# A transformer layer on one core: row copies on GpSimd, second-layer weight pieces later, query products in two passes, no dense products held back

## The chip, the cores and the metric

The kernel runs on one core of a Trainium2 chip. The core has five engines that run side by side and meet at semaphores: TensorE (matrix products, PE in the profile; its weight loads are PEld), VectorE (DVE), ScalarE (ACT), GpSimd (POOL) and SyncE (SP, which here only starts DMAs). TensorE writes to the accumulators (PSUM), which VectorE and ScalarE read; the other memory on the core is SBUF. The metric is the device time of one execution in microseconds, lower is better.

## What is computed

Four batches of 512 tokens, 256 wide. Each token is embedded as a softmax over four bases, goes through one attention layer with 16 heads of 16 columns (causal, after a layer norm), and then through a mixture of experts: a router picks two of four experts per token.

```python
h = _L0_tok_ref(x, 2, coeff_weight, base_embed_weight, lang_bias)     # coeff softmax @ bases
h = h + _L0_attn_ref(_layernorm(h), w_qkv, w_proj)
h = h + _L0_ffn_ref(_layernorm(h), rW1, rb1, rW2, rb2, We1, be1, We2, be2)

# inside _L0_ffn_ref
rh = gelu(x @ rW1 + rb1);  router_probs = softmax(rh @ rW2 + rb2)
expert_weights, expert_indices = top_k(router_probs, 2)
for e in range(E):                      # E = 4
    xi = x * token_mask[..., e:e + 1]
    h = gelu(xi @ We1[e] + be1[e])      # 256 -> 1024
    out = out + (h @ We2[e] + be2[e]) * combine_w[..., e:e + 1]
```

## The kernel before

Since a token is a mix of four bases, keys, queries and values of a head are products of small matrices; the kernel never forms the 256-wide rows. A token's row after attention is a list `Z` of 68 numbers (16 heads x 4 bases and the 4 coefficients), and the weight matrices of the router and the experts' first layers are folded with the bases to 68 rows (`fold`).

**Precision.** A product of full precision is made either from fp32 operands, which TensorE takes in several passes (two matmul instructions in the trace), or from operands in a rounded format (F32R), of which one pass suffices. Where F32R is used, a number is split into a rounded high part and the rest as a low part, and the parts are multiplied separately and summed.

**The order.** One list, written by `step_order()`, is walked by every engine; each takes the items that concern it, in that order, so an item that waits holds up all that stands behind it on its engine. The list comes from the times in `AT` (by name) and `AT1` (by name and batch): an item's time is 40 times the batch (or 20 times the unit) plus its offset, and the items are sorted by it. The times are only sorting keys.

**Start.** The bases are transposed (`BcT`), multiplied with the weights (`QKV`), and from the results come `M`, `Arep` (the matrix that makes queries of keys, two heads' groups wide) and `McT`. While TensorE waits in this phase it runs products whose result nobody reads: `FILL` names, for an item, how many stand before it.

**Attention.** It runs in eight units of eight heads (two per batch). `KT` transposes the keys of a batch and ScalarE copies them to `KTs`; `variants` (GpSimd) makes four masked copies of them; `QA` multiplies `Arep` with `KTs` (512 columns, L817). A unit then has ten `S` steps (score products on TensorE, a row maximum over 1024 columns on VectorE, L1435), a `max` step that ends the unit's maxima (L1444 to L1452), a `shift`, twelve `T` steps (scores again, transposed, on TensorE; exp on ScalarE, L1113; the causal mask on GpSimd, L618) and eight `PV` steps (L937), which wait for the masks. S steps of a unit stand among the T steps of the unit before. After a batch's last PV come `Zs` (copy), `ZT` and `ZF` (transpositions), `H2` (a product for the norm, L831), `rstd2` (GpSimd, the inverse root), `zab` (VectorE, five operations L1484 to L1493: `Z` times the inverse root, the rounded high part, two copies of its halves and the low part, all into `rows`) and `ZA` (two transpositions of `rows` per batch).

**Weight pieces.** `w2` items split the second-layer weights of an expert into high and low parts on VectorE, two operations of 512 columns for each of four pieces (`w2_piece`, L1285 and L1286). The pieces of expert 0 (the dense one) and 1 are placed in attention.

**Router and dense expert.** 16 `up` products of the router with gelu, `logits`, then `route` and `places` give each token's place in its experts' lists. The first expert in the order is computed densely over three batches here (24 steps `up`, `split`, `down`; `down` is twelve matmuls, `dense_down`), the fourth batch at the very end. In this stage GpSimd writes the token rows to the experts' lists with 32 indirect DMAs (L631). `combine` adds the dense result of a batch to the sum.

**Other experts.** For each of three experts a loop over tiles of 256 tokens: rows are loaded, transposed (L994), `up` in eight steps (L1009), gelu (L1168), split (L1574, L1576), `down` (L1020), and an indirect DMA that adds. In the first tile of the first of these experts, two folds (for the fourth expert, L702) and the last two dense `down`s are put between the `up`s: `HELD = 2`.

## Time and profile before

| | |
|---|---|
| median of 3 runs | 406.56 us (406.09 to 410.69) |
| profiled execution | 407.55 us |
| its span, first to last instruction | 405.7 us |
| mean granted TensorE clock | 0.97 of 2.4 GHz |
| busy, share of the span | PE 91%, PEld 65%, DVE 67%, ACT 50%, POOL 44% |

The profile is of one execution. Busy shares are means over stages with different limits, so the reading goes by stretches. PE's busy time contains matmuls whose ends are modelled.

### The profile page before, as it was taken

What the parts mean: (1) busy time and instruction counts of PE and PEld (TensorE: products, weight loads), DVE (VectorE), ACT (ScalarE), POOL (GpSimd) and SP (SyncE); (2) the same over time, 40 slices, a digit from 0 to 9 for tenths busy, and PEclk for the clock granted to TensorE, in tenths of its full rate; (3) what the DMA queues carried; (4) which work ended last, traced back from release to release, by engine and by line L of the source; (5) the groups of instructions that cost most, each with busy time, mean ns of one, the idle gap of its engine ahead of it and who ended that gap; (6) DMA issues with size and microseconds to landing.
All of it is one profiled execution on the core that took longest, in us unless ns stands there. A gap on an engine that the chain in (4) does not pass through costs nothing.

```text
span 405.7 us, 8301 instructions
## 1 busy us (share of the span) xinstructions
PE 368.7 (91%) x3008; PEld 265.2 (65%) x3008; DVE 272.1 (67%) x548; ACT 201.5 (50%) x329; POOL 176.5 (44%) x297
## 2 busy tenths in 40 slices
PE   6978789888999999999899999996999999999892
PEld 4752354444544454554546699985699999999892
DVE  7348989999998789863236969741654554595451
ACT  1011245656566655678765444442455555555340
POOL 7556426445254425336100177772053335434340
PEclk9599969999999999999999999998999999999997
DMA  4641465800000000000200053217364333432227
GB/s 107 229 141 28 136 224 189 271 6 3 2 2 2 0 2 2 2 2 2 103 0 2 2 171 132 97 47 149 93 174 59 47 60 53 59 38 33 27 27 258
DMA packets 30042, 30.22 MB, mean 74 GB/s; under 512 B 12169, under 2 KB 26399, under 8 KB 29448
## 3 DMA queue, kind: packets, MB, share of 16 engines
q1 hardware_dynamic: 23728, 21.31, 17.3%
q0 software_dynamic: 5840, 6.62, 9.2%
q10 hardware_dynamic: 440, 1.85, 1.6%
q8 instruction: 21, 0.34, 0.3%
q14 instruction: 13, 0.11, 0.1%
HBM read 14.55 MB, written 15.86 MB: 75 GB/s over the span
## 4 chain that ended last, share of the span: by engine, by line
PE 52%; DVE 19%; issue 10%; POOL 6%; ACT 4%; DMA 4%; POOLq 1%; ACTq 1%; DVEq 0%
PE psT L1020 13%; DVE maxp L1435 9%; PE psV L937 7%; POOL expert_rows L631 6%; PE psS L1009 5%; PE psM L684 3%; PE psT L908 3%; PE psV L702 3%; DMA stream<-Yo,ids 2%; PE psS L957 2%; PE psT L749 2%; PE psT L872 2%; PE psM L817 2%; PE psS L908 1%; PE psT L866 1%
## 5 line engine op out<-in xcount | busy, mean ns | idle before, releaser
L618 POOL TENSOR_SCALAR_AFFINE_SELECT PQ<-PQ 128x256 f32<-128x256 f32 x128 | 51.5, 416 | 79.6 <-ACT PQ L1113 79.1
L1020 PE MATMUL psT<-W,hs 128*128 128x256 f32 x528 | 75.8, 283 | 0.0
L1113 ACT ACTIVATE PQ<-psT 128x1024 f32<-128x1024 f32 x64 | 54.8, 864 | 29.2 <-PE psT L908 29.0
L1020 PEld LDWEIGHTS psT<-W,hs 128*128 128x128 f32 x528 | 68.2, 189 | 0.4
L1435 DVE TENSOR_REDUCE maxp<-psT 128x8 f32<-128x1024 f32 x53 | 64.3, 1219 | 5.3 <-PE psT L872 5.0
L1168 ACT ACTIVATE h<-psS,b1e 128x256 f32<-128x256 f32 x88 | 41.4, 474 | 40.4 <-PE psS L1009 40.4
L1574 DVE CAST hs<-h 128x512 fp32r<-128x512 f32 x44 | 18.8, 426 | 46.1 <-ACT h L1168 46.1
L937 PE MATMUL psV<-PQ,Vst 128*32 128x256 f32 (+3 forms) x512 | 47.1, 444 | 0.0
L661 POOL DMA_INDIRECT stream<-Yo,ids x22 | 38.9, 1770 | 12.0 <-POOL ids L657 8.7
L737 PE MATMUL psT<-W,hl 128*128 128x256 f32 x128 | 38.8, 304 | 0.3 <-DVE LG L1502 0.3
L631 POOL DMA_INDIRECT expert_rows<-rows,dest_i x32 | 31.7, 990 | 13.8 <-issue 13.8
L1089 ACT ACTIVATE h<-psS,b1e 128x512 f32<-128x512 f32 x32 | 21.8, 688 | 31.4 <-PE psS L716 22.9
L1009 PE MATMUL psS<-Xt,W 102*128 102x256 f32 x176 | 34.7, 292 | 2.3 <-ACT Xt L1157 2.0
L739 PE MATMUL psT<-W,hl 128*128 128x256 f32 x128 | 36.6, 286 | 0.0
L740 PE MATMUL psT<-W,hl 128*128 128x256 f32 x128 | 36.5, 285 | 0.0
L1113 ACT ACTIVATE PQ<-psS 128x1024 f32<-128x1024 f32 (+1 forms) x32 | 29.3, 917 | 12.2 <-PE psS L908 12.2
L1435 DVE TENSOR_REDUCE maxp<-psS 128x8 f32<-128x1024 f32 x27 | 32.9, 1218 | 3.5 <-PE psS L872 3.2
L908 PEld LDWEIGHTS psT<-RQ,UK 64*128 64x128 f32 x162 | 14.8, 186 | 25.8 <-issue 10.6
L1576 DVE TENSOR_TENSOR hs<-h,hs 128x512 fp32r<-128x512 f32 x44 | 30.5, 693 | 1.5
L908 PE MATMUL psT<-RQ,UK 64*128 64x256 f32 (+2 forms) x162 | 29.2, 391 | 2.3 <-DVE maxp L1435 2.3
L1009 PEld LDWEIGHTS psS<-Xt,W 102*128 102x128 f32 x176 | 26.5, 192 | 4.9 <-issue 3.1
L1303 DVE CAST hl<-h 128x512 fp32r<-128x512 f32 x32 | 14.5, 453 | 21.7 <-ACT h L1089 20.2
(232 smaller groups left out, 655.3 us busy)
## 6 DMA issues: line engine op xcount, KB each, us to landing
raw<-in_L_ffn_We SPq DMA_DIRECT2D x7, 1024.0 KB, 9.1
expert_rows<-pad SPq DMA_DIRECT2D x6, 832.0 KB, 10.6
tile_rows<-expert_rows SPq DMA_DIRECT2D x11, 204.0 KB, 2.6
out<-stream SPq DMA_DIRECT2D x3, 512.0 KB, 6.4
stream<-acc SPq DMA_DIRECT2D x2, 512.0 KB, 5.3
stream<-acc POOLq DMA_DIRECT2D x2, 512.0 KB, 5.8
raw<-in_L_ffn_We ACTq DMA_DIRECT2D x1, 1024.0 KB, 5.8
W<-W SPq DMA_DIRECT2D x3, 272.0 KB
```

The lines of the kernel that those rows point to most:

```text
L618: nc.gpsimd.affine_select(out=d, in_=d, compare_op=ALU.is_ge, fill=0.0, base=0, pattern=[[0, 2], [1, P]], channel_multiplier=-1).then_inc( ...
L631: pool.indirect_dma_start(X, bass.IndirectOffsetOnAxis(ap=dest_i[:, k, t:t + 1], axis=0), rows[:, t, :], None, bounds_check=(E - 1) * TOK - 1,
L661: pool.indirect_dma_start(stream, bass.IndirectOffsetOnAxis(ap=ids[:, k:k + 1], axis=0), Yo[e % 2][:, k, :], None, bounds_check=m + (TOK + ...
L737: mm(o, hi[:, c0:c0 + P], w[:, 0, b, :], start=(b == 0 and t % 2 == 0), stop=False, skip_group_check=True)
L739: mm(o, hi[:, c0:c0 + P], w[:, 1, b, :], start=False, stop=False, skip_group_check=True)
L908: return mm(pair[:, i, c0:c1], UK[b % 2][r, side, P * kb:P * (kb + 1)], RQ2[g][r, q0:SEQ], start=True, stop=True, skip_group_check=True)
L937: last = mm(psV[32 * j:32 * j + 32, P * kb:SEQ], Vst[b % 2][:, kb, 32 * r:32 * r + 32], PQ[q % 2][:, j, c0:c1], start=(r == 0 and kb == 0) ...
L1009: done = mm(psS[:, b % 2, 0:TS], W1[W1_OF[e]][0:ZR, a, b, :], Xt[0:ZR, a, :], start=(a == 0), stop=(a == 1))
L1020: done = mm(o, hs[:, b, x, P * k:P * (k + 1)], W2[W2_OF[e]][:, w, b, :], start=(b == 0 and k == 0 and n == 0), stop=(b == EB - 1 and n == ...
L1113: A(PQ[q % 2][:, j:j + 2, c0:c1], pair_of(item)[:, :, 0:c1 - c0], ACT.Exp).then_inc(exp_done, 1)
L1168: A(hbuf[b // 2 % 2][:, TS * (b % 2):TS * (b % 2 + 1)], psS[:, b % 2, 0:TS], ACT.Gelu, bias=b1e[:, TURN[e], b:b + 1]).then_inc(s_gelu[e], 1)
L1435: v.tensor_reduce(dst, src, AX.X, ALU.max).then_inc(max_done, 1)
```

## The change

Four things. (1) `zab` is no longer an item of VectorE: GpSimd does its five operations right behind `rstd2` of the batch. (2) The times of the `w2` pieces of experts 0 and 1 are moved from 50.94 and 70.91 to 148.32 and 165. (3) `Arep` is kept as a high and a low part in F32R (one more VectorE operation), `KTs` is written in F32R, and `QA` becomes two matmuls of one pass each instead of one fp32 matmul. (4) The two dense `down`s and the `combine` of the third batch stand in the order with the others, not in the first tile. Beside these, some times differ, so that among others `QA` of batch 0's second unit, the row transpositions `ZA` and the `combine`s change places with neighbours and one `up` goes ahead of `places`; three items have other numbers of fill products and two new ones have some. Late fill products write another accumulator and wait for the first five folds.

```diff
--- before.py
+++ after.py
...
 LAST_C = BATCH - 1
-HELD = 2
 XR = 2 * ZR + E
...
-AT = dict(BcT=-66.85, QKV=-65.26, Arep=-54.83, gather1=-61.98, gather2=25.02, gather3=-18.61, more_consts=-13.48,
-          M=-55.58, McT=-53.5, fold00=3.5, fold10=6.5, fold11=9, fold20=12, fold21=16.23, w20=50.94, soft=-45.98,
-          mix=-44.11, CT=-42.29, H0=-19.85, H1=-31.08, rstd=-25.83, keys=-21.91, KT=-23.79, variants=11.48,
-          QA0=-5.09, QA1=7.73, values=7.73, max=20.38, shift=23.99, T=26.0, PV=38.57, PVstep=2.1, Zs=78.89, ZT=61.52,
-          ZF=69.82, H20=54.86, H21=92.43, rstd2=86.65, zab=92.42, ZA0=127.41, ZA1=101.28, up=199.37, upc=9.03,
-          ups=2.17, logits=10.18, LT=13.52, ex=236.31, down=2.75, comb=2.67, route=3.91, FZ0=5.93, FZ1=10.16,
-          FZ2=17.39, FZ3=21.51, FZs=1.09, fold30=4.04, fold31=5.89, w21=70.91, w22=9.3, w2s=4.48, places=4.94)
+AT = dict(BcT=-66.85, QKV=-65.62, Arep=-54.83, gather1=-61.98, gather2=25.62, gather3=-18.61, more_consts=-13.48,
+          M=-55.58, McT=-53.5, fold00=3.5, fold10=6.5, fold11=8.84, fold20=13.35, fold21=16.23, w20=148.32,
+          soft=-45.98, mix=-44.11, CT=-42.29, H0=-19.85, H1=-31.08, rstd=-25.83, keys=-21.91, KT=-23.79,
+          variants=11.48, QA0=-5.65, QA1=7.73, values=7.73, max=20.38, shift=23.99, T=26.0, PV=38.57, PVstep=2.1,
+          Zs=78.89, ZT=61.52, ZF=69.82, H20=54.86, H21=92.43, rstd2=86.65, zab=92.42, ZA0=140.49, ZA1=101.28,
+          up=199.37, upc=9.03, ups=2.17, logits=10.18, LT=13.52, ex=236.31, down=2.75, comb=1.84, route=3.91,
+          FZ0=5.93, FZ1=10.16, FZ2=17.39, FZ3=21.51, FZs=1.09, fold30=4.04, fold31=5.89, w21=165, w22=9.3, w2s=4.48,
+          places=5.08)
...
-       ('QA0', 2): -11.58, ('values', 2): 10.49, ('QA1', 2): 12.62, ('Zs', 2): 75.57, ('ZT', 2): 77.67,
-       ('ZF', 2): 80.84, ('H20', 2): 93.04, ('rstd2', 2): 93.84, ('H21', 2): 95.62, ('zab', 2): 106.85,
-       ('ZA0', 2): 107.37, ('ZA1', 2): 116.67, ('soft', 3): -50.71, ('mix', 3): -31.17, ('rstd', 3): -30.74,
+       ('H0', 2): -25.86, ('H1', 2): -23.99, ('keys', 2): -21.16, ('KT', 2): -18.84, ('variants', 2): -14.52,
+       ('QA0', 2): -11.58, ('values', 2): 7.25, ('QA1', 2): 12.62, ('Zs', 2): 75.57, ('ZT', 2): 77.67,
+       ('ZF', 2): 80.84, ('H20', 2): 93.04, ('rstd2', 2): 93.84, ('H21', 2): 95.62, ('ZA0', 2): 104.13,
+       ('zab', 2): 106.85, ('ZA1', 2): 107.2, ('soft', 3): -67.13, ('mix', 3): -31.17, ('rstd', 3): -30.74,
...
         put(a("Zs"), "Zs", b), put(a("ZT"), "ZT", b), put(a("ZF"), "ZF", b), put(a("H20"), "H2", b)
-        put(a("rstd2"), "rstd2", b), put(a("zab"), "zab", b)
+        put(a("rstd2"), "rstd2", b)
         put(a("ZA0"), "ZA", b, 0), put(a("ZA1"), "ZA", b, 1)
...
@@ -137,9 +137,8 @@
     t0, n = A["ex"], LAST_C * EB
     for j in range(n):
         put(t0 + j, "up", RB * BATCH + j), put(t0 + j + 0.1, "split", j)
-        if j < n - HELD:
-            put(t0 + j + A["down"], "down", j)
-        if j % EB == EB - 1 and j < n - 1:
+        put(t0 + j + A["down"], "down", j)
+        if j % EB == EB - 1:
             put(t0 + j + A["comb"], "combine", j // EB)
     put(t0 + A["route"], "route"), put(t0 + A["places"], "places")
...
-FILL = {('BcT',): 19, ('QKV',): 8, ('Arep',): 2, ('KT', 0): 8, ('QA', 0, 0): 8, ('S', 0, 0): 12, ('M',): 14,
-        ('McT',): 5, ('G',): 7}
+FILL = {('BcT',): 19, ('QKV',): 8, ('Arep',): 2, ('KT', 0): 8, ('QA', 0, 0): 8, ('S', 0, 0): 11, ('M',): 16,
+        ('McT',): 7, ('G',): 7, ('S', 1, 0): 2, ('S', 1, 6): 1}
...
-    KTs = place("KTs", [P, SEQ])
+    KTs = place("KTs", [P, SEQ], F32R)
...
+    Arep = place("Arep", [P, 2, 2, P], F32R)
-    Arep = place("Arep", [P, 2, P])
...
                     if b:
                         pool.wait_ge(zab_ready, b)
                     inverse_root(rstd2, sq2[:, :], 1.0 / D).then_inc(rstd2_ready, 1)
+                    pool.wait_ge(rstd2_ready, b + 1)
+                    half = ZF // 2
+                    if b == 0:
+                        pool.wait_ge(w1_filled[0], 48)
+                    r = rows[:, TB * b:TB * (b + 1), :]
+                    link(g.tensor_tensor(Zr[:, :, :], Z[:, TB * b:TB * (b + 1), 0:ZF],
+                                         rstd2[:, 1, :].rearrange("p (t o) -> p t o", o=1).broadcast_to([P, TB, ZF]), ALU.mult))
+                    link(g.tensor_copy(r[:, :, 0:ZF].bitcast(F32R), Zr[:, :, :]))
+                    g.tensor_copy(r[:, :, ZF:ZR], r[:, :, 0:half])
+                    g.tensor_copy(r[:, :, ZR + ZF:2 * ZR], r[:, :, half:ZF])
+                    g.tensor_tensor(r[:, :, ZR:ZR + ZF], Zr[:, :, :], r[:, :, 0:ZF], ALU.subtract).then_inc(zab_ready, 1)
                 elif kind == "variants":
 
...
-                        nc.gpsimd.tensor_scalar(UK[b % 2][:, s, 0:SEQ], KTs[:, :], side_mask[:, s:s + 1], 1.0,
+                        nc.gpsimd.tensor_scalar(UK[b % 2][:, s, 0:SEQ], KTs[:, :].bitcast(F32), side_mask[:, s:s + 1], 1.0,
                                                 ALU.mult, ALU.mult).then_inc(keys_ready, 1)
...
 
-            def fill(n):
-
+            def fill(item):
+
+                n = FILL.get(item, 0)
+                late = order.index(item) >= order.index(("S", 0, 2))
+                if n and late:
+                    pe.wait_ge(fold_read, folds_first)
+                bank = psV if late else psT[:, 3, :]
                 for _ in range(n):
-                    mm(psT[:, 3, 0:FILL_N], ones_b[:, :], ones_b[:, :].rearrange("p (o c) -> p o c", o=1).broadcast_to(
+                    mm(bank[:, 0:FILL_N], ones_b[:, :], ones_b[:, :].rearrange("p (o c) -> p o c", o=1).broadcast_to(
                         [P, FILL_N // P, P]), start=True, stop=True, skip_group_check=True)
 
             pe.wait_ge(consts, 1)
             for item in order:
                 kind = item[0]
-                fill(FILL.get(item, 0))
+                fill(item)
                 if kind in MISC:
                     misc_begin(item)
...
                 elif kind == "QA":
-                    mm(psM[:, :], Arep[:, item[2], :], KTs[:, :], start=True, stop=True).then_inc(misc_written, 1)
+                    mm(psM[:, :], Arep[:, item[2], 0, :], KTs[:, :], start=True, stop=False)
+                    mm(psM[:, :], Arep[:, item[2], 1, :], KTs[:, :], start=False, stop=True).then_inc(misc_written, 1)
...
 
                             fold(FOLD_AT[new[0], b])
-                        if new and new[1] is FIRST and new[0] == 1 and b in (1, 3):
-                            dense_down(D_TAIL - HELD + b // 2)
                     if old and b + 2 < EB:
...
                 elif kind == "Arep":
                     misc_wait(item)
-                    v.tensor_copy(Arep[:, :, :], psM4[:, 0:2, :]).then_inc(misc_read, 1)
+                    link(v.tensor_copy(Arep[:, :, 0, :], psM4[:, 0:2, :]))
+                    v.tensor_tensor(Arep[:, :, 1, :], psM4[:, 0:2, :], Arep[:, :, 0, :].bitcast(F32), ALU.subtract
+                                    ).then_inc(misc_read, 1)
...
                     v.tensor_reduce(sq2[:, :], quad2[:, :, :], AX.X, ALU.add).then_inc(quad2_ready, 1)
-                elif kind == "zab":
-                    b = item[1]
-                    dve.wait_ge(rstd2_ready, b + 1)
-                    link(v.tensor_tensor(Zr[:, :, :], Z[:, TB * b:TB * (b + 1), 0:ZF],
-                                         bc(rstd2[:, 1, :].rearrange("p (t o) -> p t o", o=1), [P, TB, ZF]), ALU.mult))
-                    half = ZF // 2
-                    if b == 0:
-                        dve.wait_ge(w1_filled[0], 48)
-                    r = rows[:, TB * b:TB * (b + 1), :]
-                    link(v.tensor_copy(r[:, :, 0:ZF].bitcast(F32R), Zr[:, :, :]))
-                    v.tensor_copy(r[:, :, ZF:ZR], r[:, :, 0:half])
-                    v.tensor_copy(r[:, :, ZR + ZF:2 * ZR], r[:, :, half:ZF])
-                    v.tensor_tensor(r[:, :, ZR:ZR + ZF], Zr[:, :, :], r[:, :, 0:ZF], ALU.subtract
-                                    ).then_inc(zab_ready, 1)
                 elif kind == "w2":
...
                     if i is FIRST and (e, b) in FOLD_AT:
                         fold_lo(FOLD_AT[e, b])
-                    if i is FIRST and e == 1 and b == 5:
-                        combine(LAST_C - 1)
```

## Rows read from the trace of the kernel before

**Rows 1.** The page: chain that ended last by engine, and one costly group.
```profile
PE 52%; DVE 19%; issue 10%; POOL 6%; ACT 4%; DMA 4%; POOLq 1%; ACTq 1%; DVEq 0%
...
L1168 ACT ACTIVATE h<-psS,b1e 128x256 f32<-128x256 f32 x88 | 41.4, 474 | 40.4 <-PE psS L1009 40.4
```

**Rows 2.** VectorE's timeline: start us, duration us, engine, line, operation.
```profile
120.00 0.67 DVE L1484 TENSOR_TENSOR Zr<-Z,rstd 128x272 f32<-128x272 f32 x1
...
121.89 1.21 DVE L1435 TENSOR_REDUCE maxp<-psT 128x8 f32<-128x1024 f32 x1
...
179.91 0.22 DVE L1452 TENSOR_TENSOR mexp<-nm,mexp 128x32 f32<-128x32 f32 x1
```

**Rows 3.** Windows: length; busy us (count) of PE, PEld, DVE, ACT, POOL; granted clock; DMA.
```profile
51.17:67.60 16.43, 15.01 (x124) 8.58 (x124) 14.61 (x21) 9.03 (x12) 7.31 (x16) 0.83 0.61 204
67.60:127.24 59.64, 54.51 (x556) 27.83 (x557) 58.20 (x107) 35.85 (x46) 26.91 (x59) 1.00 0.20 62
127.24:163.47 36.23, 35.70 (x368) 18.56 (x368) 31.46 (x49) 22.76 (x30) 16.33 (x37) 1.00 0.01 2
163.47:179.91 16.44, 15.93 (x176) 8.41 (x176) 13.36 (x22) 11.26 (x15) 6.33 (x16) 1.00 0.01 2
179.91:196.10 16.19, 16.19 (x171) 7.78 (x171) 4.04 (x9) 13.37 (x18) 9.08 (x22) 1.00 0.16 58
```

**Rows 4.** TensorE's timeline around the first expert tile.
```profile
273.19 0.28 PE L739 MATMUL psT<-W,hl 128*128 128x256 f32 x1
273.32 0.28 PE L740 MATMUL psT<-W,hl 128*128 128x256 f32 x1
277.09 0.62 PE L994 MATMUL psM<-ident,tile_rows 128*102 128x128 f32 x4 [3.50 <-DMA tile_rows<-expert_rows]
...
279.15 0.41 PE L737 MATMUL psT<-W,hl 128*128 128x256 f32 x1
...
281.71 0.84 PE L1009 MATMUL psS<-Xt,W 102*128 102x256 f32 x4
...
284.28 1.88 PE L702 MATMUL psV<-raw,McT 128*68 128x512 f32 x4
...
289.33 0.60 PE L994 MATMUL psM<-ident,tile_rows 128*102 128x128 f32 x4
```

**Rows 5.** Groups of VectorE by shape: count | busy us, mean ns | idle before.
```profile
L1286 DVE TENSOR_TENSOR W<-raw,W 128x512 fp32r<-128x512 f32 x16 | 11.6, 726 | 0.5
L1285 DVE CAST W<-raw 128x512 fp32r<-128x512 f32 x16 | 8.1, 506 | 0.0
...
L1352 DVE COPY Arep<-psM 128x256 f32<-128x256 f32 x1 | 0.4, 414 | 0.0
```

**Rows 6.** Chain that ended last, in order of time: start us, us, what.
```profile
15.44 3.01 PE psT L749 x14
...
131.13 1.06 PE psM L817 x2
...
147.80 1.04 PE psM L831 x8
...
172.57 0.57 PE psM L684 x4
...
196.39 0.91 PE psS L957 x4
```

**Rows 7.** A group of GpSimd by shape.
```profile
L609 POOL TENSOR_SCALAR UK<-KTs,side_mask 128x512 fp32r<-128x512 f32 x16 | 11.4, 727 | 3.8 <-ACT KTs L1070 3.8
```

**Rows 8.** GpSimd's timeline at the end of attention.
```profile
189.75 2.11 POOL L618 TENSOR_SCALAR_AFFINE_SELECT PQ<-PQ 128x256 f32<-128x256 f32 x5
...
193.47 1.14 POOL L618 TENSOR_SCALAR_AFFINE_SELECT PQ<-PQ 128x256 f32<-128x256 f32 x3 [0.51 <-ACT PQ L1113]
```

**Rows 9.** TensorE's timeline at the end of attention.
```profile
193.45 2.36 PE L937 MATMUL psV<-PQ,Vst 128*32 128x512 f32 x32
```

**Rows 10.** Windows of 2 us in the first expert tile, columns as in rows 3.
```profile
280.00:282.00 2.00, 2.00 (x11) 2.00 (x11) 1.01 (x2) 0.00 (x0) 0.00 (x0) 0.50 1.13 290
```

4 lines of the change are left out of this document (2 added, 2 removed), and 13 rows, old and new, of the table AT1.

## The prediction

> **What bounds the kernel now.** I read the page's chain of waits first: TensorE and VectorE share most of it, the rest is scattered [rows 1]. Such a mean hides stages, so I cut the span where each attention unit (eight heads of one batch) ends its row maxima; the cuts are the L1452 rows in VectorE's timeline, of which there are eight, one per unit, and the last stands in [rows 2]. The table of windows gives the busy time between the cuts [rows 3]. The reader is to see three regimes. From 67.60 to 127.24 us, three units, VectorE is busy 58.20 of 59.64 us: it sets the pace. From 127.24 to 163.47 TensorE is busy 35.70 of 36.23 and VectorE 31.46: TensorE sets it, with VectorE close. In the unit to 179.91 and the tail to 196.10 TensorE is full and VectorE has room (13.36 of 16.44, 4.04 of 16.19). So VectorE work is dear before 127 and nearly free after 163, and that is where the weight pieces are moved. After the router comes a stage in which GpSimd scatters rows to the experts and TensorE works on the dense expert; TensorE ends first and is idle for 3.50 us before the first expert tile, until that tile's rows have landed [rows 4].
>
> **Weight pieces (w2).** Eight pieces, each a cast of 506 ns and a subtraction of 726 [rows 5]: 8 x 1.23 = 9.9 us of VectorE. By the order lists of both versions all eight stand before 127 now; afterwards three come before the last unit's maximum and five after it. **Row copies (zab).** For batch 0 they hold VectorE from 120.00 to 121.89: 1.89 us [rows 2], also in the first regime. So VectorE's need there falls from 58.20 to 46.5. What is late next is TensorE. Its floor I take from the unit where it sets the pace: 16.44 us [rows 3], in which three transpositions stand beside the unit's own work, at 0.57 each [rows 6], so 14.7 for a bare unit. Three units are 44.2, to which the order adds five transpositions (2.9), one H2 (1.04) and three query products. A query product is 1.06 now, two fp32 matmuls of 512 columns; four products of that width in the rounded format took 0.91 together, so the two passes should take 0.46 [rows 6], three of them 1.4. Floor: 49.5. How close can it come? In the second regime the same account gives 2 x 14.7 + four transpositions 2.3 + H2 1.04 + two query products 2.1 = 34.9 against 36.23 measured, 0.65 lost per unit; with VectorE nearer to TensorE I allow 1.0: 52.5. Against 59.64 that is **-7.0** (bounds: -9.5 with hardly any loss; -4 if the busy 54.51 of TensorE is mostly need, less the query products).
>
> **The same edits elsewhere.** Second regime: two query products save 1.2, the copies of batch 1 leave VectorE, where only part was felt: **-1.4** (-2.2 to -0.5). Last unit: three pieces, 3.7 us, come into 3.1 us of idle VectorE: **+0.6** (0 to +1.8). The five later pieces lie in the tail, where VectorE is idle for 12 us: nothing, unless one of them stands in front of a transposition's copy.
>
> **What the copies cost GpSimd.** The trace shows no wide two-input operation there. A one-input one of 512 columns takes 727 ns [rows 7], 1.4 ns a column. The three one-input copies (272, 136 and 136 columns) are then 0.8; the two two-input ones of 272 columns are 0.4 each at that rate and 0.8 each at half of it. That is 1.6 to 2.4, above it with links up to 3.5; I take 2.4, since five operations each also have a start. The order puts them behind rstd2, and the masks queue behind them on GpSimd: PV waits for masks. Their wait for the router weights' copies (batch 0) was met long before, when SyncE sent those; no DMA is moved. For batch 2 this is the end of attention: five masks start at 189.75 and the last three at 193.47, ending at 194.61 [rows 8], while the last 32 PV matmuls run from 193.45 to 195.81 [rows 9]. 2.4 us later, the five end at 194.3 and the four after them at 195.8; only the last PV step (a quarter of the 2.36) needs the last, so it ends near 196.5: **+0.7** (0 to +2). For batches 0 and 1 GpSimd is busy less than half of the time [rows 3] and catches the delay up between masks: **+0.5** together (0 to +2). For batch 3 the router needs the copies only behind its ninth product, and they start when VectorE's would have: nothing.
>
> The Trainium skill, GPSIMD Engine Reference, section Engine selection, advises against this edit: it puts elementwise work on VectorE and gives GpSimd about twice the time for two-input operations and line rate for one input. Scaled from its section Elementwise — side-by-side cycle accounting (4497 ns for 2048 columns), the page gives as an estimate 0.60 us for each two-input operation, 2.0 in all, and the sum would be better by 0.4 us at the end of attention; no row here shows such an operation.
>
> **Start.** The query products of batch 0 (both) and the first of batch 1 save 0.6 each. Against them the Arep split adds one operation like the copy of 414 ns [rows 5] in VectorE's way to the keys, and two more fill products stand before M: 14 took 3.01 us [rows 6], so 0.43. Two and one fills at S(1,0) and S(1,6), one fewer at S(0,0), and the two before McT lie beside waits; the new wait for the first five folds is met, since these stand ahead of S(1,0) in TensorE's order. In the unit to 67.60 VectorE is at 14.61 of 16.43, so not all of it is gained: **-0.8** (+0.6 to -1.6). That unit also runs at a granted clock of 0.83 [rows 3]; if the new fills kept the clock up, about 1.5 more.
>
> **Router.** The second row transposition of batch 2 now goes before the last PV step instead of in front of the router: one transposition, **-0.6** (-1 to 0). The places product is moved one `up` later; it waited for `chosen` anyway.
>
> **No held products.** Two dense products and the combine leave the first tile. There they took TensorE from 279.15 to about 281.7, at half clock (the granted clock of 280 to 282 is 0.50 [rows 10]: 1.2 instead of 2.4 GHz, after the 3.50 us of idleness), and then, at full clock, for 12 x 0.13 = 1.6 us (the step from 273.19 to 273.32): 4.1 us, of which some lay beside the gelus [rows 4]. They go to where TensorE is idle: the last dense product ends near 273.6, two more at 1.6 us are 3.1, so 276.7, before the tile's 277.09 [rows 4]. Combine is then early too. Without them I step through the first tile: two `up`s before 279.15 as now, eight gelus of 474 ns [rows 1] in pairs that wait for VectorE's splits, so that the sixth `up` is through some 2.2 us later and the first of the tile's two folds starts near 281.4. It takes 1.88 [rows 4], its two copies on ScalarE and VectorE some 1.2 by an estimate from operations of that width, and the second fold 1.9: the next tile's transposition comes near 286.3 instead of 289.33 [rows 4], -3.0. Some of it can go: if dense work ends later than 277 (combines 0 and 1 now stand before splits), or if the clock is low under both folds, 1.9 more each. **-2.6** (-3.4 to +0.4). The tiles behind run as before, and the end of the kernel is not touched.
>
> **Sum.** -7.0 - 1.4 + 0.6 + 0.7 + 0.5 - 0.8 - 0.6 - 2.6 = -10.6. The profiled execution took 407.55 us (span 405.7 and 1.85 around it), 0.99 above the median 406.56. So 397.0 in its terms, 396.0 against the median. About 2% (8.1 us, so below 398.4) is what a measurement here can tell from no change.
>
> **Rivals.**
> *TensorE is already nearly the bound.* For it: its busy share is 91% even where VectorE is full. If 54.51 us is true need, only 5.1 and the query products' 1.8 can come back, and two nearly equal engines that change places lose part of it again: 4 in all. Against it: ends of matmuls are modelled, and the bare unit says 14.7. With -4 in place of -7.0, and -1.6 in place of -2.6 for a first tile that waits for late dense work, the sum is -6.6: 400 us.
> *More than forecast.* The clock of the unit to 67.60 holds (-1.5), the mask delays are caught up (-1.2), the units run at TensorE's floor with 0.5 lost (-1.5): 392 us.
> *GpSimd becomes the bound (slower).* The copies take X us in GpSimd's queue. Three times masks and hence PV, and once the router, come late by all that is beyond VectorE's 1.89 and GpSimd's own gaps, together taken as 2.2: 4(X - 2.2). In the sum it stands at 1.2, so it eats the other 11.8 from X = 5.2 on and makes the kernel slower by over 2% from X = 7.2; at X = 7.5 the time is about 416 us. For it: no row bounds two-input work from above. Against it: 5.2 would be over three times the one-input rate in every operation.
> *The change doesn't do what it says.* The pieces may be moved only in the list and still fall before the last maximum, with VectorE late; three do, and their price, at most 1.8 (396.0 + 1.2 = 397.2), is in the range.
>
> **How the numbers follow.** Forecast 0.50 (393.5 to 398.5), TensorE bound 0.30 (398 to 403), more 0.13 (389 to 393.5), GpSimd bound 0.07 (from 403 up); the pieces' place has no chance of its own. Likeliest: 396.0. The range 390.5 to 402.5 leaves out the ends of the last three cases. Faster by over 2%: the forecast nearly whole and "more", 0.60; slower by over 2%: half of the GpSimd case, 0.04; within 2%: the rest, 0.36.
>
> **What would show it.** The stretch that is 59.64 long becomes about 52.5, with TensorE busy over 95% and VectorE under 92%; the eight pieces stand after the seventh unit's maximum; query products take about 0.46; GpSimd's five operations about 2.4 us a batch with no PV stalled by more than 1 us before the last; TensorE has no idle time over 2 us before the first tile, which lasts about 9.5 us from transposition to transposition instead of 12.24. The prediction is wrong if the stretch stays above 56, if GpSimd's copies take over 5 us, or if the first tile doesn't shorten.

## The result, and the profile after

The changed kernel takes 403.0 us (median of 4 runs, 402.54 to 403.74); the kernel before, on the same chip, 407.81 (4 runs). The ratio is 0.9867, 95% interval 0.9825 to 0.991: 1.3% less time, clear of the interval but within the 2% that the forecast named as the least a measurement can tell; -10.6 us (2.6%) was forecast. Of the 7.0 us between the forecast's 396.0 and 403.0, 1.25 come from the median of before (406.56 then, 407.81 here); the other 5.75 are what the change gained less than forecast (4.81 instead of 10.56). Of a kernel's runs, only those near its fastest are in the ratio, so it can differ a little from that of the medians. Two later groups of runs of the unaltered changed kernel gave 403.56 us (12 runs, ratio 0.9919, 0.9875 to 0.9963) and 401.09 (6 runs, 0.9839, 0.9791 to 0.9887).

The chain of the changed kernel by engine hardly moves [rows 1]:

```profile
PE 54%; DVE 18%; issue 9%; POOL 8%; ACT 4%; DMA 3%; POOLq 1%; ACTq 0%; DVEq 0%
```

So I cut both spans at the same events: the first maximum on VectorE, the ends of the units' maxima, the first router product, the first and the last scatter, the first and the second tile's transpositions, the last `ids`, the last sum, the end. The two profiled executions differ by 4.1 us of span (405.7 and 401.6), and the table says where; the last column is what the prediction had.

| stretch | before, us | after, us | change | forecast |
|---|---|---|---|---|
| start and first two units | 67.60 | 65.61 | -1.99 | -0.8 |
| units three to five | 59.64 | 54.51 | -5.13 | -7.0 |
| units six and seven | 36.23 | 36.36 | +0.13 | -1.4 |
| last unit | 16.44 | 17.86 | +1.42 | +0.6 |
| to the first router product | 16.23 | 17.14 | +0.91 | +0.7 - 0.6 |
| to the first scatter | 35.58 | 35.48 | -0.10 | 0 |
| first to last of 32 scatters | 41.12 | 42.16 | +1.04 | 0 |
| to the first tile's transpositions | 4.25 | 4.27 | +0.02 | 0 |
| first tile | 12.24 | 10.86 | -1.38 | -2.6 |
| other tiles, to the last `ids` | 98.01 | 97.55 | -0.46 | 0 |
| to the last sum | 13.14 | 13.33 | +0.19 | 0 |
| to the end (last stores) | 5.22 | 6.47 | +1.25 | 0 |

(The forecast's +0.5 for the masks of batches 0 and 1 belongs to units five to seven.) The windows of the changed kernel, columns as in [rows 3], second unit first, then units three to five, six and seven, the last, the tail of attention, and all from the third unit on:

```profile
49.73:65.61 15.88, 13.99 (x125) 8.24 (x125) 14.27 (x21) 9.09 (x12) 7.36 (x16) 0.89 0.63 209
65.61:120.12 54.51, 52.56 (x553) 27.75 (x550) 48.42 (x86) 35.66 (x46) 27.70 (x64) 1.00 0.22 68
120.12:156.48 36.36, 35.64 (x376) 19.03 (x372) 30.64 (x45) 23.63 (x31) 18.50 (x43) 1.00 0.01 2
156.48:174.34 17.86, 16.77 (x180) 8.52 (x178) 16.06 (x28) 11.98 (x16) 7.65 (x16) 1.00 0.01 2
174.34:191.48 17.14, 15.90 (x166) 7.37 (x159) 7.27 (x14) 12.93 (x17) 12.20 (x27) 1.00 0.14 44
65.61:191.48 125.87, 120.88 (x1261) 62.66 (x1259) 102.39 (x171) 84.20 (x107) 66.05 (x149) 1.00 0.12 36
```

Units three to five, where VectorE filled 98% [rows 3], now have it at 89% and TensorE at 96%: the bound has changed hands. In the last unit VectorE went from 13.36 to 16.06 us and TensorE is idle for 1.09. The same stretch of before as one window, from the third unit to the first router product:

```profile
67.60:196.14 128.54, 122.36 (x1260) 62.63 (x1259) 107.07 (x186) 83.28 (x107) 58.65 (x134) 1.00 0.12 37
```

Over all of it, TensorE lost 1.48 us of busy time and 1.19 of its 6.18 us of idleness, 2.67 together. This one row had said ahead of the change that no more than 6.18 and the saved products were to be had.

Three of the steps, in the changed kernel. GpSimd's timeline for batch 2: five copies from 184.50 to 186.95, 2.45 us, and nine masks that had queued:

```profile
184.50 0.64 POOL L606 TENSOR_TENSOR Zr<-Z,rstd 128x272 f32<-128x272 f32 x1
185.21 0.41 POOL L608 CAST rows<-Zr 128x272 fp32r<-128x272 f32 x1
185.68 0.30 POOL L609 COPY rows<-rows 128x136 f32<-128x136 f32 x1
185.92 0.30 POOL L610 COPY rows<-rows 128x136 f32<-128x136 f32 x1
186.19 0.76 POOL L611 TENSOR_TENSOR rows<-Zr,rows 128x272 f32<-128x272 f32 x1
186.90 3.33 POOL L628 TENSOR_SCALAR_AFFINE_SELECT PQ<-PQ 128x256 f32<-128x256 f32 x9
```

TensorE's timeline, a query product in two passes, which steps the next instruction from 124.01 to 124.68, by 0.67 us; then the end of attention; then the first expert tile:

```profile
124.01 0.51 PE L832 MATMUL psM<-KTs,Arep 128*128 128x512 f32 x1
124.36 0.40 PE L833 MATMUL psM<-KTs,Arep 128*128 128x512 f32 x1
124.68 0.56 PE L924 MATMUL psT<-RQ,UK 64*128 64x256 f32 x4
...
187.09 0.62 PE L694 MATMUL psM<-ident,rows 128*102 128x128 f32 x4 [0.90 <-POOL rows L611]
...
273.39 0.62 PE L1010 MATMUL psM<-ident,tile_rows 128*102 128x128 f32 x4 [1.32 <-DMA tile_rows<-expert_rows]
...
277.79 3.29 PE L712 MATMUL psV<-raw,McT 128*68 128x512 f32 x4
...
282.48 1.93 PE L712 MATMUL psV<-raw,McT 128*68 128x512 f32 x4 [0.93 <-DVE flo L1285]
```

At 187.09 TensorE has waited 0.90 us for GpSimd's copies; the end of attention of before had no such wait (busy 16.19 of 16.19 us in the last row of [rows 3]). The first fold takes 3.29 us where the second takes 1.93: a window of 2 us under it shows TensorE busy throughout at a granted clock of 0.50, that is 1.2 instead of 2.4 GHz, as the held products had in [rows 10].

```profile
278.00:280.00 2.00, 2.00 (x3) 0.50 (x3) 1.45 (x3) 0.47 (x1) 0.00 (x0) 0.50 1.12 345
```

### The profile page after: what moved, and what is told of

It reads as the page before. It is cut to its first block, busy times and chain, and to the rows that moved or that the text cites. A ratio compares the mean times of both kernels' runs of the same rounds, so it can differ in the third digit from the quotient of the medians.

```text
span 401.6 us, 8314 instructions
## 1 busy us (share of the span) xinstructions
PE 366.3 (91%) x3014; PEld 262.5 (65%) x3014; DVE 266.8 (66%) x529; ACT 202.3 (50%) x329; POOL 187.1 (47%) x317
## 3 DMA queue, kind: packets, MB, share of 16 engines
q10 hardware_dynamic: 440, 1.85, 1.4%
## 4 chain that ended last, share of the span: by engine, by line
PE 54%; DVE 18%; issue 9%; POOL 8%; ACT 4%; DMA 3%; POOLq 1%; ACTq 0%; DVEq 0%
PE psT L1036 15%; DVE maxp L1451 8%; PE psV L953 6%; POOL expert_rows L641 6%; PE psS L1025 6%; PE psT L924 4%; PE psM L694 3%; PE psV L712 2%; PE psT L888 2%; PE psT L764 2%; PE psS L973 2%; PE psT L882 2%; PE psS L924 2%; PE psM L1010 1%; DMA stream<-Yo,ids 1%
## 5 line engine op out<-in xcount | busy, mean ns | idle before, releaser
L747 PE MATMUL psT<-W,hl 128*128 128x256 f32 x128 | 38.6, 302 | 0.7 <-DVE hl L1318 0.4
L641 POOL DMA_INDIRECT expert_rows<-rows,dest_i x32 | 32.7, 1022 | 13.8 <-issue 13.8
L749 PE MATMUL psT<-W,hl 128*128 128x256 f32 x128 | 36.0, 281 | 0.0
L750 PE MATMUL psT<-W,hl 128*128 128x256 f32 x128 | 36.0, 281 | 0.0
L924 PEld LDWEIGHTS psT<-RQ,UK 64*128 64x128 f32 x162 | 14.7, 185 | 24.7 <-issue 12.2
## 6 DMA issues: line engine op xcount, KB each, us to landing
expert_rows<-pad SPq DMA_DIRECT2D x6, 832.0 KB, 10.6
```

The lines of the kernel that those rows point to most:

```text
L641: pool.indirect_dma_start(X, bass.IndirectOffsetOnAxis(ap=dest_i[:, k, t:t + 1], axis=0), rows[:, t, :], None, bounds_check=(E - 1) * TOK - 1,
L747: mm(o, hi[:, c0:c0 + P], w[:, 0, b, :], start=(b == 0 and t % 2 == 0), stop=False, skip_group_check=True)
L749: mm(o, hi[:, c0:c0 + P], w[:, 1, b, :], start=False, stop=False, skip_group_check=True)
L924: return mm(pair[:, i, c0:c1], UK[b % 2][r, side, P * kb:P * (kb + 1)], RQ2[g][r, q0:SEQ], start=True, stop=True, skip_group_check=True)
```

## The experiments

**How they are read.** The theories. A: once VectorE is relieved, TensorE sets the pace of attention, with a need above the forecast's floor; a halved clock in the first tile and the new places of pieces and copies take the rest. B, the rival: the moved work itself, on GpSimd and in VectorE's new places, gives the gain back. Totals can't tell half a microsecond here: the first maximum comes between 25.9 and 31.7 us in the profiles of these kernels, and the last stores take 4.3 to 6.8. The stretches between repeat: units three to five took 54.5 to 54.8 us in all fourteen profiles with the changed kernel's pieces, copies and products up to there. So each run is read by its stretches, against those of after_again, a second profile of the changed kernel; the ratio, to runs of before on the same chip in the same group of runs, stands beside them.

| run | units 3 to 5 | 6, 7 | last | tail | 32 scatters | first tile | ratio to before (95%) |
|---|---|---|---|---|---|---|---|
| before | 59.64 | 36.23 | 16.44 | 16.23 | 41.12 | 12.24 | 1 |
| changed kernel | 54.51 | 36.36 | 17.86 | 17.14 | 42.16 | 10.86 | 0.9867 (0.9825 to 0.991) |
| after_again | 54.72 | 36.29 | 17.86 | 17.14 | 42.23 | 10.73 | 0.9919 (0.9875 to 0.9963) |
| undo_pieces | 60.33 | 36.22 | 16.04 | 16.94 | 42.20 | 10.89 | 0.9951 (0.9928 to 0.9975) |
| undo_copies | 55.06 | 36.84 | 17.88 | 16.99 | 42.22 | 10.57 | 0.9909 (0.9876 to 0.9941) |
| undo_query | 55.54 | 37.22 | 17.87 | 17.17 | 42.17 | 10.74 | 0.9937 (0.9906 to 0.9969) |
| undo_held | 54.80 | 36.29 | 17.86 | 17.17 | 42.20 | 13.01 | 0.9927 (0.9893 to 0.9961) |
| only_pieces (on before) | 56.34 | 36.22 | 18.29 | 15.94 | 41.88 | 13.06 | 0.9982 (0.994 to 1.0023) |
| one_pass | 54.07 | 35.84 | 17.86 | 17.15 | 42.20 | 11.58 | 0.9818 (0.9771 to 0.9865) |
| late_pieces | 54.76 | 36.29 | 16.02 | 18.53 | 42.17 | 11.55 | 0.9969 (0.9923 to 1.0016) |
| spread_pieces | 54.76 | 36.32 | 16.00 | 17.43 | 42.16 | 10.89 | 0.9871 (0.9802 to 0.9941) |
| za_back | 54.77 | 36.29 | 17.87 | 17.54 | 42.17 | 11.49 | 0.9938 (0.9896 to 0.998) |
| keep_clock | 54.80 | 36.29 | 17.86 | 17.15 | 42.19 | 9.18 | 0.988 (0.9801 to 0.9958) |
| fill_back | 54.78 | 36.29 | 17.88 | 17.14 | 42.19 | 10.88 | 0.9919 (0.9872 to 0.9966) |
| sched_back | 54.74 | 36.22 | 17.86 | 17.15 | 41.90 | 10.81 | 0.9794 (0.9751 to 0.9836) |
| best2 | 54.77 | 36.23 | 16.01 | 17.84 | 42.20 | 9.18 | 0.9799 (0.9745 to 0.9853) |
| best3 | 54.55 | 36.35 | 16.02 | 17.45 | 42.18 | 9.18 | 0.9787 (0.9736 to 0.9838) |
| best4 | 54.74 | 36.31 | 16.03 | 16.95 | 41.98 | 9.19 | 0.9767 (0.9727 to 0.9806) |
| pair_changed | 54.75 | 36.29 | 17.86 | 17.13 | 42.21 | 10.59 | 0.9839 (0.9791 to 0.9887) |
| pair_best3 | 54.54 | 36.35 | 16.01 | 17.44 | 42.16 | 9.18 | 0.9762 (0.9729 to 0.9795) |

> The changed kernel unaltered, beside the next three on the same chip. Both theories: 403 us within the spread (402 to 405), and the stretch from the end of the first unit's maxima to the first router product 141.7 us as in its first trace, while the start before it may differ by up to 3 us from run to run, as it did between the four runs before this one (47.4 to 53.1 us).

It came so: 126.01 us from the third unit to the router, beside 125.87 in the first profile.

**Each part undone.** The pieces where they were (406.26 us, 12 runs):

```diff
-w20=148.32 ... w21=165
+w20=50.94 ... w21=70.91
```

> The changed kernel with one part undone: the eight second-layer weight pieces stand in VectorE's order where they stood before (from the third to the fifth attention unit). Theory A (TensorE sets the pace of nearly every unit after the change, and its need there is higher than the forecast's floor): VectorE is busy 48.4 of the 54.5 us of units three to five in the changed kernel; 9.9 us more make 58.3, so these units need about 59.5, +5.0, and the eighth unit gives back its +1.4: about +3.6, 406.6 us. Theory B (the pieces cost nearly as much where they are now as where they were, by standing in front of row maxima): less than +1.5, below 404.5 us.

Units three to five: +5.61; the last unit -1.82, the tail -0.20. From the third unit to the first router product 129.53 us against 126.01: +3.52. That is A's sense and size. But not all of the 5.61 is VectorE's: in this profile the granted clock fell inside the fourth unit, after TensorE had waited 0.35 and 0.96 us for row maxima, and the unit took 21.08 us at a mean clock of 0.92, where before, which has the same pieces there, took 20.18 at 1.00. The two rows, undo_pieces and before:

```profile
83.54:104.62 21.08, 19.31 (x188) 9.74 (x189) 19.88 (x32) 12.38 (x15) 9.31 (x20) 0.92 0.01 2
87.11:107.29 20.18, 18.13 (x188) 9.04 (x190) 19.90 (x34) 12.32 (x17) 10.45 (x21) 1.00 0.01 2
```

With some 0.9 of it the clock, each of the 9.9 us of VectorE's work cost 0.48 to 0.57 us in these units.

The copies on VectorE, for batch 1 at the time that before has for them (404.54 us, 7 runs):

```diff
-('zab', 1): 75.88
+('zab', 1): 94.93
...
-        put(a("rstd2"), "rstd2", b)
+        put(a("rstd2"), "rstd2", b), put(a("zab"), "zab", b)
...
-                    link(g.tensor_copy(r[:, :, 0:ZF].bitcast(F32R), Zr[:, :, :]))
...
+                    link(v.tensor_copy(r[:, :, 0:ZF].bitcast(F32R), Zr[:, :, :]))
```

> The changed kernel with one part undone: the normed row copies are made by VectorE again. Theory A (TensorE sets the pace): 1.9 us more of VectorE in a unit where VectorE is busy 17.5 of 19.4, and in two where it has room: +0.5 us (0 to +1.2), and the masks are on time at the end of attention, -0.7: in all within 1 us of 403.0. Theory B (the copies on GpSimd hold up masks and so the PV products, and that is where the gain went): the fifth to seventh unit and the end of attention become shorter by 1.5 us or more, below 401.5 us.

+0.34 in units three to five, +0.55 in six and seven, -0.15 in the tail: 0.76 in all (126.77) for three times 1.89 us on VectorE. Nothing became shorter by 1.5, so B's version of it falls: the copies are better on GpSimd, and a microsecond taken from VectorE is worth little here, 0.13 net of what the same copies cost on GpSimd.

Query products as one fp32 product (405.98 us, 12 runs):

```diff
-                    mm(psM[:, :], Arep[:, item[2], 0, :], KTs[:, :], start=True, stop=False)
-                    mm(psM[:, :], Arep[:, item[2], 1, :], KTs[:, :], start=False, stop=True).then_inc(misc_written, 1)
+                    mm(psM[:, :], Arep[:, item[2], :], KTs[:, :], start=True, stop=True).then_inc(misc_written, 1)
```

> The changed kernel with one part undone: query products are one fp32 product each again, without the split of Arep. In the two traces a product steps the next instruction by 1.05 us in one fp32 product and by 0.67 in two passes, so 0.38 each. Theory A (TensorE sets the pace): five of the eight lie in units where TensorE is full, 1.9, three at the start, where some is felt, 0.6, less 0.4 for the split: +2.1, 405.1 us. Theory B (VectorE or GpSimd sets the pace of these units, TensorE has room): +0.5 or less.

+0.82 in units three to five and +0.93 in six and seven, for five products that are 0.38 longer, 1.9 together. From the third unit to the router 127.80 against 126.01, +1.79: here a microsecond of TensorE costs 0.94. That is A. (Its start was also 4.0 us later, of which the three products there explain a part only, see below.)

The held products back in the first tile (405.95 us, 12 runs):

```diff
+                        if new and new[1] is FIRST and new[0] == 1 and b in (1, 3):
+                            dense_down(D_TAIL - HELD + b // 2)
```

> The changed kernel with one part undone: two dense products and the third combine are held for the first expert tile again. Theory A (the tile is on the path, and the end of the kernel follows it): the tile goes from 10.9 us back to 12.2, +1.4, 404.4 us. Theory B (a later stage takes the tile's gain back, so the end does not follow): within 0.5 us of 403.0.

The tile took 13.01 instead of 10.73, and the stretch behind it 97.97 instead of 97.60: +2.65 for both. Nothing later takes it back. It is more than A's +1.4, but before, with the same items in its tile, took 12.24, and the clock tells the two apart: the mean granted clock over the tile is 0.77 in undo_held, 0.86 in before and 0.84 in after_again. At like clocks the held products cost 12.24 - 10.73 = 1.5, which is A's figure; the other 0.8 is the clock of this one profile.

**TensorE's work taken away, and the pieces moved alone.**

```diff
-                    mm(psM[:, :], Arep[:, item[2], 0, :], KTs[:, :], start=True, stop=False)
-                    mm(psM[:, :], Arep[:, item[2], 1, :], KTs[:, :], start=False, stop=True).then_inc(misc_written, 1)
+                    mm(psM[:, :], Arep[:, item[2], 0, :], KTs[:, :], start=True, stop=True).then_inc(misc_written, 1)
```

> The changed kernel with the second pass of every query product left out (the queries then carry only the rounded format of their matrix): TensorE has one matmul of 512 columns less in each of the eight, 0.32 us by the step in its trace. Theory A (TensorE sets the pace of units three to seven): with five of them in these units they go from 54.6 + 36.3 us to 1.2 to 1.6 us less. Theory B (VectorE's row maxima set the pace, as before the change): less than 0.5.

This kernel leaves the low part of `Arep` out. 400.55 us (6 runs). 54.07 and 35.84: 0.65 and 0.45 less, 1.10 together. In its trace the single pass steps the next instruction by 0.43, so the product is 0.24 shorter, not 0.32; five are 1.2, and 1.10 of it arrives. A's size was off, its sense holds. The windows of units three to five and six and seven:

```profile
67.03:121.10 54.07, 52.08 (x553) 27.47 (x555) 48.25 (x86) 35.74 (x46) 27.91 (x64) 1.00 0.23 69
121.10:156.94 35.84, 35.06 (x372) 18.75 (x370) 30.41 (x44) 23.16 (x31) 18.29 (x42) 1.00 0.01 2
```

The kernel before with the pieces' two times alone changed (407.5 us, 12 runs):

> The kernel before with one part of the change alone: the weight pieces where the changed kernel has them. Theory A (TensorE is the next bound, close behind VectorE): units three to five go from 59.6 us to about 55.6 (TensorE was busy 54.5 there), the last unit grows by 1.4: about -2.6, 405.2 us by the median of before of the same runs less 2.6. Theory B (VectorE alone sets these units, as the forecast had it): 9.9 us of VectorE leave, the units go to about 53 and the kernel gains 5 or more.

Against before: -3.30 in units three to five, +1.85 in the last, -0.29 in the tail: -1.75, and A's -4.0 in the three units was too much too. The ratio, 0.9982, holds no gain at all: in the profile the scatter took 0.76 longer, and the first and the next tile 13.06 (at a mean granted clock of 0.77) and 9.42 us, where 12.24 and 8.21 were before.

**The last unit and the tail.** Pieces behind the last maxima:

```diff
-w20=148.32 ... w21=165 ... w2s=4.48
+w20=168 ... w21=170 ... w2s=3
```

> The changed kernel with all eight weight pieces behind the last unit's maxima. Theory A (the three pieces that stand in front of row maxima in the last unit cost what that unit grew by): the unit goes from 17.9 us to 16.5, the pieces then lie beside 9.4 us of idle VectorE in the tail, where at most 0.5 is lost again: -0.9 to -1.4. Theory B (the last unit grew because TensorE work moved into it): 17.9 stays within 0.4, and the pieces cost up to 1 us in the tail: 0 to +1.

406.16 us (12 runs). The last unit fell to 16.02, by 1.84, so the pieces were what it grew by: A. But the tail grew by 1.39, B's part of it and somewhat more. GpSimd's timeline shows why: while VectorE ran pieces, the copies, 2.45 us above, took 3.5 (from 180.78 to 184.30), and the ten masks ahead of them 6.09, where nine took 3.33 above:

```profile
172.73 6.09 POOL L628 TENSOR_SCALAR_AFFINE_SELECT PQ<-PQ 128x256 f32<-128x256 f32 x10 [0.51 <-ACT PQ L1127]
...
181.48 0.49 POOL L608 CAST rows<-Zr 128x272 fp32r<-128x272 f32 x1
182.03 0.64 POOL L609 COPY rows<-rows 128x136 f32<-128x136 f32 x1
182.62 0.49 POOL L610 COPY rows<-rows 128x136 f32<-128x136 f32 x1
183.07 1.22 POOL L611 TENSOR_TENSOR rows<-Zr,rows 128x272 f32<-128x272 f32 x1
```

Three of the eight in the router's gaps instead:

```diff
+W2_AT = (161.76, 165, 169.48, 173.96, 178.44, 214, 223, 223.5)
...
-        put(A["w20"] + A["w2s"] * k, "w2", 0, k), put(A["w21"] + A["w2s"] * k, "w2", 1, k)
+        put(W2_AT[k], "w2", 0, k), put(W2_AT[4 + k], "w2", 1, k)
```

> The changed kernel with no weight piece in front of the last unit's maxima, five behind them as now, and the last three in VectorE's gaps of the router (3.4 and 2.3 us long, 1.15 us a piece). Theory A (in front of row maxima a piece costs 0.6 us, since TensorE and VectorE feed each other there, and beside GpSimd's copies it slows these; in the router's gaps it costs nothing): the last unit 16.0 us instead of 17.9, the tail 17.1 to 17.3, the router as now: -1.5 to -1.8. Theory B (a piece costs about the same wherever it is put): within 0.5 of the changed kernel.

402.0 us (6 runs). 16.00 and 17.43: -1.86 and +0.29, and the way to the first scatter stayed at 35.58. A.

The second row transposition of batch 2 put back behind the last PV step:

```diff
-('ZA1', 2): 107.2
+('ZA1', 2): 116.67
```

> The changed kernel with one part undone: the second row transposition of the third batch stands behind the last PV step again. Theory A (the moved transposition waits 0.90 us for GpSimd's copies in front of the last PV step, and that is what the end of attention lost): the stretch from the last unit's maxima to the first router product goes from 17.1 us to 16.2, the kernel by -0.9. Theory B (the last PV step waits for GpSimd's late masks anyway): 17.1 stays, and the transposition comes on top, up to +0.4.

405.61 us (12 runs). The tail became 17.54, +0.40, as B says: the moved transposition had gained 0.40 us. TensorE's timeline shows the wait of 0.90 unmoved, since the first transposition has it too, and a new one of 0.59 for masks behind it:

```profile
190.85 0.62 PE L694 MATMUL psM<-ident,rows 128*102 128x128 f32 x4 [0.90 <-POOL rows L611]
...
192.95 2.36 PE L953 MATMUL psV<-PQ,Vst 128*32 128x512 f32 x32 [0.59 <-POOL PQ L628]
```

**The clock of the first tile.**

```diff
+            def keep(n):
+                for _ in range(n):
+                    mm(psT[:, 3, 0:FILL_N], ones_b[:, :], ones_b[:, :].rearrange("p (o c) -> p o c", o=1).broadcast_to(
+                        [P, FILL_N // P, P]), start=True, stop=True, skip_group_check=True)
...
+                if first:
+                    pe.wait_ge(comb_done, TB * 2)
+                    keep(KEEP[0])
                 if new:
                     turn_rows(*new)
+                if first:
+                    keep(KEEP[1])
...
+                        if first and b in (1, 3):
+                            keep(KEEP[2])
```

> The changed kernel with fill products (bf16 products of ones into a free bank) around the first expert tile: 12 before its transpositions, 6 behind them, 3 each behind the second and fourth up product. Theory A (the first tile is long because TensorE had waited and its clock is then halved under the first fold): the clock stays at 1.0, the fold takes 1.9 us instead of 3.3, the tile 9.5 instead of 10.9, and the kernel is 1.4 us faster than the changed one. Theory B (the fold waits for its copies, or the clock falls whatever TensorE does): the tile stays at 10.9 us or grows by the fills, up to +1.

402.95 us (6 runs). The fills are 12 products before the tile's transpositions, 6 behind them and 3 behind each of two `up`s. The tile took 9.18, in this profile and in the four below that have the same fills; TensorE's timeline:

```profile
277.25 1.47 PE L1043 MATMUL psT<-ones_b 128*128 128x256 bf16 x12 [0.37 <-issue]
...
282.69 1.88 PE L713 MATMUL psV<-raw,McT 128*68 128x512 f32 x4
...
285.97 1.93 PE L713 MATMUL psV<-raw,McT 128*68 128x512 f32 x4 [0.93 <-DVE flo L1299]
```

The first fold takes 1.88 us, not 3.29, and the tile is 1.55 shorter. A: the clock, not the folds' copies, made up the difference. All profiles without held products agree: the mean granted clock over the tile is 1.00 in the five with these fills (9.18 us), 0.84 in nine (10.57 to 10.89) and 0.70 or 0.71 in one_pass, late_pieces and za_back (11.49 to 11.58), so the longer tiles in these three rows of the table are the clock's and not their edits'.

**The start.** The fill products as before:

```diff
-('S', 0, 0): 11, ('M',): 16, ('McT',): 7, ('G',): 7, ('S', 1, 0): 2, ('S', 1, 6): 1}
+('S', 0, 0): 12, ('M',): 14, ('McT',): 5, ('G',): 7}
```

> The changed kernel with one part undone: the fill products of the start as before (14 before M, 5 before McT, 12 before the first scores, none in the second unit). Theory A (the new fills hold TensorE's clock at the start, which was half from 10 to 18 us in the trace of before): the first maximum comes about 1.5 us later on the median, 404.5 to 405.5 us. Theory B (the clock at the start falls or not from run to run, whatever the fills): within 0.7 us of the changed kernel; the single profile can't tell, the medians of twelve runs can.

405.35 us (12 runs), ratio 0.9919: as high as the highest of the three figures of the changed kernel. The figure lies in A's range, but za_back, which keeps the change's fills and ran beside it, took 405.61: it doesn't decide. What varies is seen in the chain of waits, here of the changed kernel and of undo_query:

```profile
11.32 2.58 PE psM L797 x24
13.90 2.87 PE psT L764 x16
```

```profile
11.56 4.91 PE psM L797 x24
16.47 3.43 PE psT L764 x16
```

The same 24 products for `QKV` take 2.58 or 4.91 us. They took 4.91 in before too, and there the windows show the granted clock low; here from 8 to 22 us for before, the changed kernel and best3:

```profile
8.00:22.00 14.00, 13.76 (x72) 10.60 (x69) 6.33 (x34) 0.22 (x1) 7.87 (x9) 0.63 0.61 193
8.00:22.00 14.00, 12.46 (x79) 9.44 (x77) 7.42 (x38) 0.21 (x1) 7.92 (x9) 0.88 0.63 194
8.00:22.00 14.00, 11.69 (x95) 9.26 (x92) 7.42 (x38) 1.30 (x3) 9.07 (x11) 1.00 0.65 199
```

The first maximum came at 29.95, 28.28 and 25.95 in that order (31.31 in undo_query). Both profiles with the whole start of before (before, only_pieces) have the slow products, that of fill_back, with only the fills of before, has the fast ones, and among those of the changed kernel's start both occur. So the clock makes the difference of the starts, and whether the change made a fast one likelier stays open.

**The scatter.**

```diff
-comb=1.84 ... places=5.08
+comb=2.67 ... places=4.94
```

> The changed kernel with the due times of the combines and of the places product as before. Theory A (the scatter is longer because other operations of VectorE now stand beside it: the four longest scatters of the changed kernel begin while one of VectorE's subtractions runs): with these back in phase, first to last scatter goes from 42.2 us towards 41.1, -0.5 to -1.1. Theory B (something else in the change moved it): 42.2 stays.

401.01 us (6 runs), a low total that its profile, of an execution of 405.40, can't explain; 41.90 against 42.23, so the due times are worth 0.3 of the 1.04 at most. In the changed kernel's GpSimd timeline the second scatter is the longest of the 32:

```profile
226.96 1.14 POOL L641 DMA_INDIRECT expert_rows<-rows,dest_i  x1 [4.33 <-issue]
228.40 1.51 POOL L641 DMA_INDIRECT expert_rows<-rows,dest_i  x1 [0.30 <-issue]
```

A scatter that doesn't stand out takes 0.97; each of the six that take over 1.1 begins while a VectorE operation that reads and writes SBUF runs. So do 13 of the 26 others, so this is no proof.

**Together.** The fills around the tile, the spread pieces and the transposition back (best2); the same with the transposition where the change put it (best3); and with only two pieces ahead of the copies, two in the router's gaps and four in the dense stage (best4: `W2_AT = (161.76, 165, 214, 223, 250, 252, 254, 256)`).

> The changed kernel with the three edits together: fill products around the first expert tile, the pieces out of the last unit, the transposition behind the last PV step. Theory A (three separate costs): -1.5, -1.6 and -0.9 add to -4.0 against the changed kernel, some 399.5 us. Theory B (they share one limit): no more than -2.5.

> The changed kernel with the fill products around the first tile and the pieces out of the last unit, the transposition where the changed kernel has it. Theory A (both costs are separate, and the transposition behind the last PV step was a loss of 0.4): last unit 16.0, tile 9.2, some 3.1 us less than the changed kernel, 399.5 us. Theory B: no better than 401.

> As the run before it, but only two pieces stand between the last maxima and the copies of the third batch, two in the router's gaps, and four in the dense stage, where VectorE waits most of the time. Theory A (pieces beside GpSimd's copies slow these, and the copies hold up the last PV step): the stretch from the last maxima to the first router product goes from 17.4 us to 16.5 or less, another -0.9. Theory B (the copies themselves hold up the end of attention): 17.1 or more; and the four pieces may lengthen the scatter by up to 1 us.

399.47, 398.67 and 398.77 us (6 runs each). From the third unit to the last `ids` the changed kernel took 316.2 and 316.5 us, these 314.1, 313.5 and 313.7. So in best3 2.7 of the 3.1 expected came. Best2 gained 2.1 to 2.4 where A had 4.0: it pays 0.4 for the transposition again instead of gaining 0.9, and so lands on B's side. In best4 the tail fell to 16.95, short of A's 16.5, so part of its loss is the copies' own; and the rows waited longer for the end of its dense work, 5.3 us from the last scatter to the first tile where best3 has 4.6, which took the gain.

The totals of different groups differ too much for a verdict (sched_back), so the changed kernel and best3 ran side by side once more:

> The changed kernel unaltered, side by side with the next run. 403 us within the spread of its start (401 to 405); units three to five 54.7 us, the last unit 17.9, the first tile 10.6 to 11.6.

> The changed kernel with the fills around the first tile and the pieces out of the last unit, a second time. Theory A (the two costs found are real and add up): 2.7 us less from the third unit to the last ids, as in its first profile, and 2 to 3.5 us less in the median than the run beside it. Theory B (the lower time of the first measurement came from lucky starts): within 1 us of the run beside it.

401.09 and 397.98 us, ratios 0.9839 (0.9791 to 0.9887) and 0.9762 (0.9729 to 0.9795). The two profiles happen to start alike (first maxima at 26.82 and 26.83); from the third unit to the last `ids` they take 316.12 and 313.50, -2.62. A: the clock in the tile and the pieces in the last unit are two real costs, and best3 beats both kernels, the changed one by 3.1 us in the median; the two intervals just touch, so the stretches, alike in two profiles of each, carry this.

## Why the prediction was wrong

**The step that failed** is "What is late next is TensorE. Its floor I take from the unit where it sets the pace", and the sum that was built on it. The direction was right: VectorE was the bound of units three to five, it was relieved, and TensorE took over. But the sum credited 7.2 us to the stretch from the third unit to the router (-7.0 - 1.4 + 0.6 + 0.5 + 0.7 - 0.6), and 2.67 came. TensorE was busy for 122.36 of these 128.54 us: with 1.9 saved in products, 7.2 meant that it would stand still for 0.9 in 121 us, and it stands still for 5.0. I had read the units one by one and taken the last, in which no products of a following unit stand, for a bare unit. Counted in the trace of before, it has 160 TensorE instructions of its own, while units three to five have 172 to 176 each. Scaled by that count, as an estimate, a bare unit is 15.9 us instead of 14.7, and the floor about 53.6 instead of 49.5 (with 0.67 for a query product); 54.51 came. VectorE's relief was taken too large as well: its busy time there fell to 48.42, not 46.5. The rival "TensorE is already nearly the bound" named this with 400 us, and even it kept the gains of the other stretches. The slopes of the experiments say it best: in this stretch a microsecond of TensorE costs about 0.9 (one_pass, undo_query), one of VectorE 0.13 (undo_copies, net), 0.33 (only_pieces, in units three to five) or some 0.5 (undo_pieces, there).

**Point by point.**
*Query products*: 0.67 us, not 0.46; 0.38 saved each instead of 0.60. Why these two passes take longer than half of the four products from which I scaled, no run shows. Mis-sized.
*Units six and seven, -1.4*: nothing came. Undoing the products costs 0.93 there and undoing the copies 0.55, so both savings are real, but the changed order has 376 TensorE instructions in this stretch where 368 were [rows 3]: score and PV products that stood in neighbouring stretches before.
*Last unit, +0.6*: +1.42 here, +1.85 alone on before; late_pieces and spread_pieces give all of it back. VectorE's 3.1 us of idleness was not free room: pieces ahead of the last maxima make these late. TensorE's waits for their accumulators come to only 1.0 us there, against 0.6 in spread_pieces; in part the stretches trade work, since eight PV products of the tail are started in the last unit now. Last unit and tail together are the safer measure: 35.00 us in the changed kernel, 33.43 in spread_pieces, 32.98 in undo_pieces. The changed kernel's figure lies within the stated bounds (up to +1.8), badly placed in them; the one on before just outside.
*Copies on GpSimd*: 2.45 us against 2.4, right, the two-input ones at 0.64 and 0.76. The estimate of 0.60 from the Trainium skill (GPSIMD Engine Reference, section Elementwise — side-by-side cycle accounting) is a little low; its advice against such work on GpSimd (section Engine selection) did not hold here, where the edit was worth 0.76 with GpSimd busy for about half of this stretch (66.05 of 125.87 us).
*End of attention, +0.7, and router, -0.6*: together +0.1 was forecast. Without any piece in the last unit and the tail (undo_pieces), both take 32.98 us where before has 32.67: +0.31. The moved transposition gave 0.40 of its 0.6 (za_back); the other 0.7 is by difference the copies', in which the row transpositions wait 0.90 us for them. So the first term was right and the second two thirds right. What the changed kernel lost beyond, 2.02, is the pieces': those ahead of the last maxima, and those that lengthen GpSimd's work beside them. *Masks of batches 0 and 1, +0.5*: no run separates it.
*No held products, -2.6*: -1.4 in the tile and -0.5 behind it. The held products were worth 1.5 at like clocks (undo_held). The prediction put the low clock in as 1.9 "if the clock is low under both folds"; it was low under one, 1.41 more. Dense work ended ahead of the rows, as stepped (its last product starts at 271.79); with the clock held the tile takes 9.18, and 9.5 had been said. The mechanism was right, the clock decided.
*Start, -0.8*: -1.99 in these two profiles, within a spread that goes with the clock and that no part of the change was shown to cause; where it was better than forecast, that was luck.
*Not in the sum at all*: the scatter, +1.04 in every version of the changed kernel, cause open (0.76 with the pieces moved alone, 0.3 less with two due times back); and the last stores, +1.25, which vary from run to run.
*GpSimd as the bound*: it decided from copies of 5.2 us, and they took 2.45.
